# Four transformer layers in one program: spare bf16 products in the norms, mask rows loaded first, transposes one slot later, direct writes of the head parts

**Trace summary.** How to read it: one execution, slowest core, us unless ns; L and a number is a source line. 1 busy time by engine, 2 the same in 40 slices (tenths; PEclk the granted TensorE clock), 3 DMA queues, 4 the chain that set the end, 5 groups by cost and what they waited for, 6 DMA issues and landing times. The chain is left out here.

```text
span 4096.1 us, 69983 instructions
## 1 busy us (share of the span) xinstructions
PE 3050.8 (74%) x19729; PEld 1870.4 (46%) x19778; DVE 2388.0 (58%) x5571; ACT 1446.1 (35%) x3108; POOL 904.1 (22%) x976
## 2 busy tenths in 40 slices
PE   4787533157777767999988996677789974458799
PEld 3555433135555545444434554455554451135344
DVE  4665751167777755333336875555455569984555
ACT  1555101025555543333334662344432221113321
POOL 1222018623333321000002222222210034431000
PEclk9998566569998986999996996788879975559899
DMA  3332213433333301000001110222200000000000
GB/s 64 45 43 68 68 46 55 70 53 46 46 40 45 43 12 47 0 1 0 0 2 23 27 23 11 35 33 37 43 2 0 0 3 0 0 5 22 4 1 20
DMA packets 125775, 111.03 MB, mean 27 GB/s; under 512 B 25177, under 2 KB 115938, under 8 KB 121570
## 3 DMA queue, kind: packets, MB, share of 16 engines
q1 hardware_dynamic: 103474, 93.91, 13.3%
q0 software_dynamic: 20912, 12.58, 2.0%
q10 hardware_dynamic: 1152, 1.61, 0.1%
HBM read 35.28 MB, written 13.86 MB: 12 GB/s over the span
## 5 line engine op out<-in xcount | busy, mean ns | idle before, releaser
L1395 DVE TENSOR_TENSOR f1eHS<-f1eSG,bank 128x512 f32<-128x512 f32 x256 | 175.8, 687 | 320.6 <-PE bank L1323 234.6
L549 ACT ACTIVATE a1PR<-bank 128x384 f32<-128x384 f32 x512 | 242.5, 490 | 189.6 <-PE bank L607 188.0
L1301 PE MATMUL bank<-f1NT,f1W 128*128 (+1 forms) x576 | 297.5, 598 | 15.6 <-DMA f1eSELB<-in_sel 15.4
L782 DVE TENSOR_REDUCE a1NM<-bank 128x3 f32<-128x384 f32 x512 | 262.8, 549 | 69.6 <-PE bank L589 68.0
L1323 PE MATMUL bank<-f1eHS,f1W 128*128 128x512 f32 x576 | 293.8, 592 | 1.2
L1354 ACT ACTIVATE f1eSG<-bank,f1eFB 128x512 f32<-128x512 f32 x256 | 175.9, 687 | 284.0 <-PE bank L1301 162.1
L782 DVE TENSOR_REDUCE a4NM<-bank 128x3 f32<-128x384 f32 x256 | 133.5, 550 | 135.1 <-PE bank L589 134.9
L785 DVE TENSOR_REDUCE a2NMQ<-bank 128x2 f32<-128x512 f32 x256 | 169.5, 685 | 58.1 <-PE bank L593 54.8
L782 DVE TENSOR_REDUCE a0NM<-bank 128x3 f32<-128x384 f32 x256 | 135.1, 551 | 91.5 <-PE bank L589 90.0
L549 ACT ACTIVATE a4PR<-bank 128x384 f32<-128x384 f32 x256 | 121.3, 490 | 188.4 <-PE bank L607 187.5
L1301 PEld LDWEIGHTS bank<-f1NT,f1W 128*128 128x128 f32 x576 | 109.4, 191 | 156.3 <-issue 154.7
(11 more groups left out here) (631 smaller groups left out, 8485.8 us busy)
## 6 DMA issues: line engine op xcount, KB each, us to landing
a1QH<-a1SPL SPq DMA_DIRECT2D x96, 64.0 KB
a1KH<-a1SPL SPq DMA_DIRECT2D x96, 64.0 KB
a1QH<-a1QH SPq DMA_DIRECT2D x96, 64.0 KB
a1KH<-a1KH SPq DMA_DIRECT2D x96, 64.0 KB
f1W<-in_w SPq DMA_DIRECT2D x2, 2304.0 KB, 11.2
sums<-rZT SPq DMA_DIRECT2D x2, 2112.0 KB
sW<-in_w SPq DMA_DIRECT2D x1, 4096.0 KB, 12.3
xLD<-sums SPq DMA_DIRECT2D x16, 256.0 KB, 5.8
```

Source lines behind the costliest of these rows:

```text
L549: nc.scalar.activation(PR[:, h % 8, :], bank[2 + h % 2][:, 0:NC], ACT.Exp, scale=SCALE)\
L782: v.tensor_reduce(NM3[:, h, :], S_BANK[h % 3][:, 0:NC].rearrange("p (n k) -> p n k", n=3), AX, ALU.max, negate=True).then_inc(s_used.sem, 1)
L1301: pe.matmul(bank[q][:, :], W1[:, m * P:(m + 1) * P], x, start=True, stop=True).then_inc(g_ready.sem, 1)
L1395: v.tensor_tensor(HS[:, m % 4, :], a, bank[4 + (j * NBC + kth[m]) % 2][:, :], ALU.mult).then_inc(hs_ready.sem, 1)
```

**Timings so far.**

- time, median of 3: 4116.64 us (4107.08 to 4124.58)
- profiled execution, its time: 4097.87 us
- its span: 4096.1 us
- mean granted TensorE clock: 0.829
- TensorE matmul busy: 3050.8 us, 74%
- VectorE busy: 2388.0 us, 58%
- ScalarE busy: 1446.1 us, 35%
- GpSimd busy: 904.1 us, 22%

**Task.**

```python
def _layernorm(x, axis=-1, eps=1e-05):
    m = jnp.mean(x, axis=axis, keepdims=True)
    v = jnp.var(x, axis=axis, keepdims=True)
    return (x - m) / jnp.sqrt(v + eps)
...
    h = _layernorm(x, axis=-1) * (1 + ca) + sa
    x = x + ga * _L0_attn_ref(h, L0_attn_w_qkv, L0_attn_w_out, L0_attn_bandha_gate)
    h = _layernorm(x, axis=-1) * (1 + cb) + sb
    x = x + gb * _L0_ffn_ref(h, L0_ffn_gate_w, L0_ffn_gate_bias, L0_ffn_w_gate, L0_ffn_w_up, L0_ffn_w_down)
...
def _L1_attn_ref(X, Wq, Wk, Wv, Wo, lambda_q1, lambda_k1, lambda_q2, lambda_k2, rms_scale):
...
        A1 = jnp.where(causal, A1, neg_inf)
        A2 = jnp.where(causal, A2, neg_inf)
        attn = jax.nn.softmax(A1, axis=-1) - lam[None, :, None, None] * jax.nn.softmax(A2, axis=-1)
        O = jnp.einsum('bhqk,bhkd->bhqd', attn, V)
```

**Modification.** In a norm phase TensorE computes six spare products per step, bf16, 128x256, in three pairs, into bank 7, which nothing reads; the router's logits use bank 6 alone instead of banks 6 and 7, so TensorE waits for the copy of the sequence just before. In the attentions the DMAs of the mask rows are issued ahead of the weights, and the copies of mask rows for the second and third buffer are spread over the slots of the first steps. The transposes of the contexts, and with them the pieces behind them, come one slot later, as do three of the slots L_NMQ; a1 issues its scores over 28 slots instead of 27. In a0, a1 and a2 each part goes from `SPL` to all its groups of `QH` and `KH` by DMAs of its own; before, one group was written from `SPL` and the others were copied from that group once it had landed. In a4 that stays, and its split comes one slot earlier.

```diff
-                    hi_ready=R, ..., high_sent=32, mid_sent=32, parts_sent=16 * 10, high_sent_1=32 * (R - 1), mid_sent_1=32 * (R - 1), parts_sent_1=16 * 8 * (R - 1),
+                    hi_ready=R, ..., high_sent=32 * copies, mid_sent=32 * copies, parts_sent=16 * (14 - 4 * copies),
...
-        L_SPLIT = [5] if rope else [L_QK[r] + 2 for r in range(R)]
+        L_SPLIT = [4] if rope else [L_QK[r] + 2 for r in range(R)]
...
-        L_NMQ = [15, 27] if diff else [7, 13]
+        L_NMQ = [16, 28] if diff else [8, 13]
...
-        turn_at = {4 * PK * (s + 1) + 3: s for s in range(NS)}
+        turn_at = {4 * PK * (s + 1) + 4: s for s in range(NS)}
...
-        L_LAST = 4 * PK * NS + 3 - NH
+        L_LAST = 4 * PK * NS + 4 - NH
...
+            for dst, src in ((QC, "qrows"), (KC, "krows")):
+                sp.dma_start(dst[32:P, :].bitcast(F32), c.ins[src if causal or dst is KC else "norows"]).then_inc(rows_in, 16)
             for dst, src in loads:
                 sp.dma_start(dst, c.ins[src]).then_inc(w_in, 16)
-            for dst, src in ((QC, "qrows"), (KC, "krows")):
-                sp.dma_start(dst[32:P, :].bitcast(F32), c.ins[src if causal or dst is KC else "norows"]).then_inc(rows_in, 16)
...
-                            sp.dma_start(QH[group(first_q[a]), j, heads, :], SPL[:, r, a, 0, :]).then_inc(sent.sem, 16)
-                            sp.dma_start(KH[group(first_k[a]), j, kheads, :], SPL[0:KR, r, a, 1, :]).then_inc(sent.sem, 16)
-                        for a, sent in ((0, high_sent[r]), (1, mid_sent[r])):
+                            for n, pair in enumerate(PAIRS):
+                                if pair[0] == a and (not copies or n == first_q[a]):
+                                    sp.dma_start(QH[group(n), j, heads, :], SPL[:, r, a, 0, :]).then_inc((sent if copies else parts_sent[r]).sem, 16)
+                                if pair[1] == a and (not copies or n == first_k[a]):
+                                    sp.dma_start(KH[group(n), j, kheads, :], SPL[0:KR, r, a, 1, :]).then_inc((sent if copies else parts_sent[r]).sem, 16)
+                        for a, sent in ((0, high_sent[r]), (1, mid_sent[r])) if copies else ():
...
+            L_FILL = (L_SQ - 1, L_VE, L_DG, L_XN)
+            fill(0, range(4))
...
-                if isinstance(t, int) and t < -1:
-                    fill(t + 4)
+                    for part in range(4 if isinstance(t, int) and t < -1 else 0):
+                        if h == L_FILL[part]:
+                            fill(t + 4, (part,))
...
+            spare = c.ONES[:, :].bitcast(BF16)
+            def busy(n):
+                for _ in range(n):
+                    pe.matmul(bank[7][:, 0:2 * P], spare[:, 0:P], spare[:, :], start=True, stop=True)
             def step(t, m):
+                busy(2)
                 if has(0, t) and centered:
...
+                busy(2)
                 if has(-1, t):
...
+                busy(2)
                 if E and has(-4, t):
-                    b, d = t - 4, m % 2
+                    b = t - 4
                     after(pe, hr, b)
-                    after(pe, lg, b - 2)
+                    after(pe, lg, b - 1)
...
-        attention_phase(c, dict(ln, name="a1", score_slots=27, layer=1, ...
+        attention_phase(c, dict(ln, name="a1", score_slots=28, layer=1, ...
```

More of the change, by code:

```diff
@@ L332, in attention_phase @@
         rows_in, rows_ready = c.sem(cfg["name"][0:2] + "rows_in"), c.sem(cfg["name"][0:2] + "rows_ready")
+        copies = int(bool(rope))
         S = signals(c, mean_ready=int(centered), xc_ready=int(centered), sq_ready=1, var_ready=1, ve_ready=1, rs_ready=1, dg_ready=1, bc_ready=1,
                     xn_ready=1, h_ready=1, qk_ready=QK, qk_copied=QK, half_ready=int(bool(rope)), rope_ready=int(bool(rope)),
-                    hi_ready=R, res_ready=R, mid_ready=R, lo_ready=R, high_sent=32, mid_sent=32, parts_sent=16 * 10, high_sent_1=32 * (R - 1), mid_sent_1=32 * (R - 1), parts_sent_1=16 * 8 * (R - 1),
+                    hi_ready=R, res_ready=R, mid_ready=R, lo_ready=R, high_sent=32 * copies, mid_sent=32 * copies, parts_sent=16 * (14 - 4 * copies),
+                    high_sent_1=32 * copies * (R - 1), mid_sent_1=32 * copies * (R - 1), parts_sent_1=16 * (12 - 4 * copies) * (R - 1),
                     v_ready=1, v_copied=1, s_ready=NH, s_used=NH, nmq_ready=4 * int(causal), mt_ready=2, mhi_ready=2, mlo_ready=2, go=2,
@@ L733, in _, with fill @@
         def _(v):
-            def fill(j):
+            def fill(j, parts):
                 if j == 0:
                     v.wait_ge(rows_in, 32)
[L737 to L741, removed]
+                for part in parts:
+                    rows = (slice(32, 64), slice(64, KROWS))[part // 2]
+                    dst, src, n = ((QH, QC, NH), (KH, KC, HK))[part % 2]
+                    v.tensor_copy(dst[rows, j, :, :], src[rows, :].unsqueeze(1).to_broadcast([rows.stop - rows.start, n, T])).then_inc(rows_ready, 1)
+            L_FILL = (L_SQ - 1, L_VE, L_DG, L_XN)
+            fill(0, range(4))
             v.wait_ge(w_in, NW)
@@ L962, in step @@
                     mm.then_inc(var.sem, 1)
+                busy(2)
                 if E and has(-4, t):
-                    b, d = t - 4, m % 2
+                    b = t - 4
                     after(pe, hr, b)
-                    after(pe, lg, b - 2)
+                    after(pe, lg, b - 1)
                     for n in range(2):
-                        mm = pe.matmul(bank[6 + d][:, n * E:(n + 1) * E], H[:, m % 4, n * P:(n + 1) * P], WR[:, :],
+                        mm = pe.matmul(bank[6][:, n * E:(n + 1) * E], H[:, m % 4, n * P:(n + 1) * P], WR[:, :],
                                        start=True, stop=True)
@@ L1038, in step @@
                     v.tensor_copy(LG[:, bass.ds(b * 2, 2) if not isinstance(b, int) else slice(2 * b, 2 * b + 2), 0:E],
-                                  bank[6 + m % 2][:, 0:2 * E].rearrange("p (n e) -> p n e", n=2)).then_inc(lg.sem, 1)
+                                  bank[6][:, 0:2 * E].rearrange("p (n e) -> p n e", n=2)).then_inc(lg.sem, 1)
             steps(v, step)
@@ L1943, in build @@
         sparse_ffn(c, dict(xnorm, name="f0", layer=0, nmod=3, gmod=5, wr="wr0", E=64, CAP=128, w2="w2_0"))
-        attention_phase(c, dict(ln, name="a1", score_slots=27, layer=1, NH=32, HK=32, HV=16, VW=16, CW=256, causal=True, diff=True,
+        attention_phase(c, dict(ln, name="a1", score_slots=28, layer=1, NH=32, HK=32, HV=16, VW=16, CW=256, causal=True, diff=True,
                                 cscale="cscale", wq="wq1", wk="wk1", wv="wv1", wo="wo1", src=c.XT, dst=c.XT))
```

**Outcome.** Faster: a run takes 1.3% less time than it did.

The kernel after took 4049.8 us (median of 4 runs, 4040.69 to 4064.76), the kernel before 4111.86 us (median of 4, 4089.21 to 4124.58). The ratio is 0.9867, 95% interval 0.9829 to 0.9905: about 55 us faster (the two medians are 62 us apart). The profiled execution after has a span of 4063.0 us against 4096.1 us, a mean granted clock of 0.845 against 0.829.

What follows compares the result with a forecast made beforehand. No one engine was taken to bound the kernel; each touched stretch has its own limit. Norms minus 36, a1's transposes minus 12, direct writes minus 5, mask rows minus 8: minus 61, some 5 lost, 4060 us, range 3995 to 4125.

Steps and rivals of the forecast that it cites:

- some 5 taken off: Whole kernel: the gains summing to minus 61 us overlap, and 5 or so are lost in the slots.
- Norm phases, minus 36 forecast: All eight norm phases: spare products lift the clock to 1.00, about minus 36 us together.
- forecast as minus 18: f0's norm: about 62 us long, its work halves to 31, plus 13 for spare products: minus 18 us.
- forecast as minus 8: f1's norm, partly at low clock: minus 8 us.
- forecast as minus 10: f2's norm: from about 45 us to 35 as the clock rises, minus 10 us.
- The price of a spare product: Norm phases: 0.11 us each at full clock, 13 us per phase, about 100 us over eight.
- The clock was the main risk: Norm phases: clock stays 0.50, products cost some 110 us, about 4200 us in all; slower by over 0.5%: 0.15.
- The second attention's slots, minus 12 forecast: a1: one more slot hides the transposes' 23.1 us wait for ScalarE's copy; a1M's 32.8 us stay; minus 12 us.
- Direct writes, minus 5 forecast: Direct parts save the second hop, for which TensorE waited 11.1 us in a0: minus 5 us.
- Mask rows first, minus 8 forecast: Attentions: a1's 8.2 us wait becomes about 3, weights land later; minus 2 us for each attention, minus 8.

**Why the prediction was right, and which of its terms were not.**

The forecast was 4060 us, 57 us less than the 4116.64 us known then (61 summed up, some 5 taken off), and 4049.8 us were measured, 55 us less than before by the ratio. The total is right, but the terms for the slots and for the direct writes were far off to opposite sides, and the one for the mask rows probably too small, so that it came out this close is partly luck. The main cause is twofold. The later slots in the attentions give about 45 us: alone they bring the kernel to 0.9891 of its time, and the second attention (a1) from 613.1 to 567.2 us. The spare products in the norm phases give about 37 us: alone they bring it to 0.9911. Against them stands a cost, the direct writes of the parts, 1.0048 alone, about 20 us. Mask rows first, with the last attention's split one slot earlier, give 0.9947, about 22 us with an interval from 8 to 36. The product of the four is 0.980; 0.9867 was measured for all. Four half-widths of about 0.3% and the 0.4% of the whole add up, as a root of squares, to 0.75%, so the difference of 0.7% is not established as an interaction.

- **Norm phases, minus 36 forecast.** Right in size for the norm changes alone (37), by terms that missed to both sides. The norm phase f0 (ahead of the feed-forward part of layer 0; f1 and f2 stand so in layers 1 and 2), forecast as minus 18, went from 47.6 to 32.8 us, minus 15, with the granted clock from 0.50 to 0.96; f1's, forecast as minus 8, from its usual 47.5 us (in four of five profiles without the spare products) to 32.3 in all three with them, minus 15. The step that failed is f2's, forecast as minus 10 because the clock was expected to rise in every phase. In the profile of the changed kernel it stayed at 0.50 for the whole phase, TensorE busy 58.00 of 58 us, and the phase took 51.3 us instead of 37.5. With the norm phases changed alone the same phase ran at 1.00 and took 27.2 us, minus 10 as forecast. The same code thus has two outcomes 24 us apart, and the changed kernel's runs spread over 24 us too, though no trace pairs them one by one.
- **The price of a spare product.** It was put at 0.11 us at full clock, about 100 us for all 960. In the changed kernel's profile they were busy for 181.4 us, 0.19 us each; in f2's norm phase it was 17.9 us for 97 of them at 1.00 and 28.3 us for 95 at 0.50. What they add to a phase is less than that: in f2's, where the clock stayed at 0.50, 120 of them cost 13.8 us, 0.12 us each, half of the 0.22 that was put down for this clock.
- **The clock was the main risk, and it was named.** The warning was that all norms might stay at 0.50 and cost 110 us, 26 in each slow phase. It came true in one phase of eight, and cost 13.8 us there. The Trainium skill ("TensorE: Matmul & The Clock Gate", "Part 1: The HAM clock gate") says that the gate knows the two levels 1.2 and 2.4 GHz and that when it opens varies between runs of one kernel. The traces agree with the first: the settled stretches show 0.50 or 1.00. For the second no kernel here has two profiles; the nearest is f2's norm phase, which is the same code in two kernels and differs. The page calls throttled the default and activity what releases it. Here TensorE was busy for 58.00 of 58 us, its weight loads for 53.01 of them, and the granted clock stayed at 0.50.
- **The second attention's slots, minus 12 forecast.** The step that failed is the wait that was taken for fixed, so the term was undersized almost fourfold. The prediction took half of the 23.1 us that the transposes waited for ScalarE's copy and held the 32.8 us behind the maxima's second part (a1M) to stay. That wait fell to 8.6 us. TensorE's idle time went with it: over 480 us of the steady part an estimated 82 us with the later slots alone, for the work in which it had been idle for 107.5 us before. The granted clock is not the reason, 0.93 in that stretch before and after. But the two waits are not the whole story. Moving the transposes alone took the wait for a1M from 25.8 to 4.2 us there and gave only 11.6 us in a1, with no less idle time (an estimated 110 us) and a granted clock of 0.97, so that even this gain may be the clock's: the maxima's transposes, which use the same bank 7, then waited 19.6 us instead of 14.2 for the context, and the scores 44.1 instead of 19.3 us for ScalarE's exponentials. Only with the maxima's transposes and the scores moved too did a1 gain 45.9 us. How much each of these two brings was not measured.
- **Direct writes, minus 5 forecast.** Wrong sign. The saved hop was priced, the added load was not. The number of packets on the SyncE queue rose from 103,474 to 143,794 for the same 93.91 MB, and between 100 and 380 us, in the first attention (a0), that queue's share of the DMA engines' time from 29.9% to 37.0% (38.1% with the direct writes alone). TensorE then waited longer for the small DMA that brings the maxima (25.5 us to 36.6 with the direct writes alone), and a0 grew from 301.9 to 318.5 us. It was not the parts that came later: the 11.1 us that TensorE waited for the second hop became 8.7 us for the direct writes. With the copies put back into the changed kernel a0 fell from 317.5 to 304.1 us. That the direct writes cost this is shown; that it is by their packets standing before the small DMA is argued from the wait and the share. The Trainium skill ("DMA: Bandwidth & Descriptors", "Issuing engines are not separate DMA queues") says that DMAs of different issuers interleave on the same 16 engines; the longest landing of the maxima, issued by GpSimd, rose from 5.1 to 7.1 us while SyncE's writes grew, which agrees, though the median stayed at 2.1 us.
- **Mask rows first, minus 8 forecast.** About 22 us alone, but the interval begins at 8, so that the term was too small is likely and not established. The wait for the rows fell from 8.2 to 2.4 us in a1, and with this part alone the attention started 6.5 us sooner, so the whole of the saved wait came through; the forecast had let only 2 us through for each attention, fearing that the weights would land later. In the whole change less is left of it: over the starts of the four attentions (from the last product of the phase before to the first probability product) the traces show 20.6 us less with this part alone and 6.5 in the changed kernel. The first attention's start makes most of that difference, and it varies between 86 and 93 us among kernels that left it alone.

**What to carry to other kernels.**

When one slot of distance is added between a producer and the user of a shared bank, ask of every wait at that place whether it stays, and move all users of the bank together: a distance opened in one place can close in another. Fewer hops need not be cheaper when they mean more packets beside a small transfer that the critical path waits for. Where the granted clock has two outcomes for the same code, read the phase in several executions before putting a number on it; filler work made the bad outcome worse (f2's norm 37.5 to 51.3 us) and the good one of f0's norm no better (31.2 us without it, 32.8 with it); what it bought is that the good one came more often.

**What the runs showed of the hardware that was not expected.**

- TensorE stayed at a granted clock of 0.50 for 58 us of uninterrupted busy time in f2's norm, which has no products for the mean. It had fallen from 1.00 at the start of the phase, where TensorE was busy for 2.54 of 6 us and then, while the weights were loaded, for 3.53 of 6. In f0's norm, where it was down at 0.50 at the start as well (3.23 of 5 us busy), it read 0.88 in the next 5 us and 1.00 after them, and all three profiles that had the spare products show the same 32.8 us.
- Without spare products the norm phases of f0, f1 and f3 have two outcomes too: f0's took 47.6 us in four profiles and 31.2 in one, f1's 47.5 or 47.6 in four and 34.6 in one, f3's 31.9 or 32.0 in four and 47.6 in one. f2's took 37.5 in all five. The spare products took the spread of f0, f1 and f3 away in the three profiles that have them (32.8, 32.3 and 32.5 or 32.6 us) and brought one into f2. The nine runs with the norms alone lie within 12 us (4056.34 to 4068.02), where 28 of the kernel before lie within 54 (4077.21 to 4131.69) and ten of each of three kernels without spare products within 25 to 51.
